# A graph layer pair on one core: the one-hot products in bf16 parts, and the ring's row copies issued by SyncE and ScalarE in turn

## The chip, the cores and the metric

The kernel runs on one core of one Trainium2 chip. The time is the device time of one execution in microseconds, and lower is better. The core has TensorE (PE, with its weight loads PEld), VectorE (DVE), ScalarE (ACT), GpSimd (POOL) and SyncE (SP), which run their own instruction streams in order and meet at semaphores. An instruction that waits holds everything behind it on its engine. That holds for DMAs too, which are issued by instructions of SP, ACT or POOL.

## The reference

```
x: (12500, 256); src, dst: 200000 edges, sorted by dst
# layer 0, K = 4 heads of R = 16
ZU     = x @ U[k]                       # (12500, 4*16)
logits = sum_r ZU[src] * ZU[dst] / 4    # one per edge and head
alpha  = softmax of the logits over the edges that share a dst
agg    = segment_sum(alpha * ZU[src], dst)
ssa    = sum_k w_k agg_k @ U_k^T
Zh     = 0.5 x + 0.5 ssa ;  DZ = Zh @ D^T ;  residual = Zh - DZ @ D
x      = layernorm(x + relu(Zh + 0.5 residual @ D - 0.05))
# layer 1: attention weights of the first 12500 edges alone
xt     = x @ W ; alpha = softmax over 4 heads of leaky_relu(<xt[src],al> + <xt[dst],ar>)
x      = layernorm(x + head-weighted sum of xt[dst], repeated for the 4 heads)
```

## The kernel before

The 12500 nodes are 98 node tiles of 128, and the 200000 sorted edges are 1563 edge tiles of 128. A **step** is one edge tile together with one node tile whose edges it holds. An edge tile that crosses into the next node tile is taken twice, so there are 1660 steps, walked in order: 52 **blocks** of B = 32 steps, each block four **groups** g0 to g3 of G = 8 steps. Block b means the block itself; its parts are named g0(b) to g3(b).

**First stage** (to about 75 us). PE projects x to Z, ACT copies it to `zf` (SBUF, f32) and SP stores it to the DRAM table `z_table`. Index tables are made besides.

**The loop over blocks** (75 to about 2200 us). For each block:

- POOL gathers the source rows: one indirect DMA per edge tile (line 558) from `z_table` into `ring`, in gather groups of 8. `ring` has 32 slots, four gather groups. Gather group q waits until the steps that use group q-4 are copied out (line 555 loads that number from the table `frees`, line 556 waits for the semaphore `copied`).
- SP copies each step's rows out of the ring into `zs` (`copy_steps`, one DMA a step, line 427). Before a group's 8 DMAs it loads 8 slot numbers (line 415) and two counts (line 421), and waits until the ring's tiles are there (`tiles_in`, line 424). After them, `landed` (lines 407 and 408) waits until the group before has landed, and adds one to `copied`. Only SP adds to `copied`, one step group at a time, in order.
- DVE makes 32 one-hot matrices of 128x128 (line 829) from the edges' node numbers, PE transposes them (1247), ACT copies the transposes out of PSUM (1459). `expand` (PE, 1258) multiplies them with `zf` to give each edge its destination's row.
- DVE's `head_products` (lines 838 and 841) give the logits. A chain of scans between DVE and PE gives the running maximum over each segment, ending with line 948, which sets `x_ready`; ACT takes the exponential (1495).
- DVE weighs the rows (`weigh`, 962), PE adds them up by the one-hots (`add_up`, 1272), ACT copies the sums (1472), DVE scans them over steps (`scan_steps`, 867), and ACT stores finished states to `acc` (`store_states`, 1449). `scan_steps` for block b-1 waits until the states of block b-2 are stored.
- Beside these, period b multiplies two node tiles of x by a matrix (PE, 1285). ACT copies the product to `xmz` (1505, `xmz_copied`) and SP stores it (461) and loads the next two tiles (450). That is inside SP's `turn(b)`, between the copies of g1(b) and g2(b): it waits for `xmz_copied` of period b-1.

Work of different blocks overlaps: while period b runs the scans for block b, it prepares the one-hots for b+1, and SP copies rows for b+1.

**The last stages** (from about 2200 us): layer 0's dense part over 14 groups of 7 node tiles (rows of x loaded by line 484, `xmz` by 487), then layer 1 with gathers of its own, both unchanged.

The order of instructions on each engine is the order in which the code is written; nothing reorders it.

Of the kernel before, what the change touches and what calls it, by code (L numbers as in the profile page):

```python
# [41 lines left out]
P = 128  # L42
N = 12500
E = 200000
D = 256
# [20 lines left out]
NSPARE = 4  # L66
AW = KR + K
# [33 lines left out]
def top(ap):  # L101

    return ap.bitcast(BF16).rearrange("p (c two) -> p c two", two=2)[:, :, 1]
# [20 lines left out]
def program(nc, x, xT, src_rows, dst_rows, u, dmat, head_w, weight, attn_l, attn_r, out):  # L124
    ctx = ExitStack()
    with ctx:
# [23 lines left out]
        zf = part((NT + 1) * KR).rearrange("p (t c) -> p t c", c=KR)  # L150
# [4 lines left out]
        at[0] = NT * D + 4 - AW * (B + 1) - 2 * B * P  # L155
        oflat = arena[:, at[0]:at[0] + 4 * S]
        onehot0 = part(B * P)
        onehotT = part(B * P).rearrange("p (j e) -> p j e", j=B)
        spare_at = at[0] - AW * (B + 1)
# [17 lines left out]
        gT = acc[:, :, :].rearrange("p t c -> p (t c)")[:, 0:GB * 512].rearrange("p (r d) -> p r d", r=GB)  # L177
        xto = sb("xto", [P, 2, T7, WW])
# [9 lines left out]
        src_all = zs_flat[:, S:2 * S].bitcast(I32).rearrange("p (g e) -> p g e", e=P)  # L188
        sslot = sb("sslot", [P, S], I32)
# [49 lines left out]
        onehot1 = (xto_flat[:, 0:(B - G) * P], xin_flat[:, 0:G * P])  # L239
        xat = [G * P]  # L240

        def hot(h, j):

            if h == 0:
                return onehot0[:, j * P:(j + 1) * P]
            return onehot1[0][:, j * P:(j + 1) * P] if j < B - G else onehot1[1][:, (j - B + G) * P:(j - B + G + 1) * P]
# [12 lines left out]
        state_a = arena[:, spare_at:spare_at + AW * (B + 1)].rearrange("p (c j) -> p c j", c=AW)  # L259
# [50 lines left out]
        x_in = [sem(f"x_in{i}") for i in range(len(xq))]  # L310
        weights_read = sem("weights_read")
# [22 lines left out]
        scale_ready, weighted = sem("scale_ready"), sem("weighted")  # L334
# [45 lines left out]
        def _(sp):  # L380
# [28 lines left out]

            def copy_steps(b, h, g, uses):  # L410
# [25 lines left out]
            for g in range(2):  # L436
                copy_steps(0, 0, g, 1)
# [14 lines left out]
            def turn(b, h, uses, store, load):  # L452

                for g in range(2):
                    copy_steps(b, h, g, uses)
# [8 lines left out]
                for g in range(2, NG):  # L464
                    copy_steps(b, h, g, uses)

            for g in range(2, NG):
                copy_steps(0, 0, g, 1)
            sp.wait_ge(prep_read, 6)
            load_tiles(0, 0)  # L470
            for g in range(NG):
                copy_steps(1, 1, g, 1)
            with nc.sync.Fori(1, NB // 2 - 2) as i:
                for h in range(2):
                    turn(2 * i + h, h, i + 1, True, True)
# [16 lines left out]
            sp.wait_ge(sums_ps, (B // Q) * (NB - 1))  # L492
            for g in (0, 1, 2, *range(6, 11)):
                load_rows(g)
# [6 lines left out]
            for g in range(3, 6):  # L501
                load_rows(g)
# [5 lines left out]
            for g in range(11, NG7):  # L508
                load_rows(g)
# [94 lines left out]
        def _(dve):  # L604
# [10 lines left out]
            V.memset(zf[:, NT, :], 0.0)  # L615
# [60 lines left out]

            dve.wait_ge(src_in, 16)
# [57 lines left out]

            dve.wait_ge(tab_ps, 3)
# [19 lines left out]
            V.tensor_copy(arow, arowf).then_inc(tab_read, 1)  # L756

# [4 lines left out]
            last.then_inc(tab_read, 1)  # L762

# [60 lines left out]
            def make_onehot(b, h, g, reused):  # L824
# [3 lines left out]
                for j in range(g * G, (g + 1) * G):  # L828
                    last = V.tensor_scalar(hot(h, j), iota_b[:, :], didx[:, h, j:j + 1], None, ALU.is_equal)  # L829
# [55 lines left out]
            def period(b, h, uses, reused=True, more=True):  # L885
# [78 lines left out]
                for g in range(NG):  # L964
                    weigh(g)
# [169 lines left out]
        def _(pe):  # L1135
# [126 lines left out]
            def add_up(b, h, q0, q1):  # L1262

                for q in range(q0, q1):
# [3 lines left out]
                    if q % 2 == 0:  # L1268

                        pe.wait_ge(weighted, NG * b + q // 2 + 1)  # L1270
# [379 lines left out]
```

## Time and profile before

| what | value |
|---|---|
| median of 3 runs | 2590.6 us (2589.74 to 2621.99) |
| the profiled execution, its own time | 2599.61 us |
| its span, first to last instruction | 2597.8 us |
| busy: PE, DVE, POOL, ACT | 75%, 65%, 66%, 44% of the span |
| first and last x_ready (line 948) of the 52 blocks | 143.1 and 2178.7 us |
| first and last gather of the loop | 75.4 and 2143.9 us |

Times of the trace are microseconds from the span's first instruction. An operation's idle time before it stands in brackets, with what ended it. SPq and POOLq are the sequencers' own instructions, which issue DMAs, load registers and wait.

### The profile page before, as it was taken

How to read it: one execution, taken by the hardware profiler on the slowest of the kernel's cores; microseconds unless marked ns; L12 is line 12 of the kernel's file. 1: busy time of each engine (PE TensorE's matmuls, PEld its weight loads, DVE VectorE, ACT ScalarE, POOL GpSimd, SP SyncE). 2: the span in 40 equal slices, each digit the busy share in tenths (PEclk: the TensorE clock that was granted, in tenths of full speed). 3: DMA queues.
4: the chain of work that ended last, by engine and by line, in shares of the span. 5: the costliest groups of instructions: out<-in, count | busy, mean ns of one | idle time of the engine just before them, and what ended most of it. 6: DMA issues, size and time to landing. Idle time of an engine off the chain costs nothing.

```text
span 2597.8 us, 51172 instructions
## 1 busy us (share of the span) xinstructions
PE 1945.1 (75%) x11921; PEld 1679.1 (65%) x11922; DVE 1686.0 (65%) x5415; ACT 1152.8 (44%) x3036; POOL 1724.2 (66%) x1832
## 2 busy tenths in 40 slices
PE   9586966869768876776876877867757767967786
PEld 9475855758657765765765766857646657646675
DVE  5465665766657577577577576575766765855767
ACT  1024344443443444354444444443544443555777
POOL 2676677777677677767777777677677772127774
PEclk8657667575675677576676675665767765979987
DMA  9322223223232233232332332223223325944544
GB/s 286 70 60 62 65 61 73 65 61 68 56 72 63 61 71 72 62 69 63 69 72 61 73 68 64 62 64 68 64 60 72 71 61 177 306 146 133 160 149 129
DMA packets 406587, 232.88 MB, mean 90 GB/s; under 512 B 284096, under 2 KB 371434, under 8 KB 406506
## 3 DMA queue, kind: packets, MB, share of 16 engines
q1 hardware_dynamic: 346666, 154.11, 21.8%
q0 software_dynamic: 59840, 77.87, 13.9%
q8 instruction: 29, 0.48, 0.1%
q14 instruction: 52, 0.43, 0.1%
HBM read 134.80 MB, written 42.55 MB: 68 GB/s over the span
## 4 chain that ended last, share of the span: by engine, by line
POOL 32%; issue 21%; PE 16%; DMA 11%; SPq 11%; DVE 6%; ACT 2%; POOLq 1%; DVEq 0%; ACTq 0%
POOL arena L558 28%; SPq L427 10%; DMA arena<-z_table,sslot 9%; PE bank L1272 3%; PE bank L1258 3%; POOL xin L597 2%; PE bank L1157 2%; POOL xTb L599 2%; PE bank L1379 2%; DMA xTb<-x_table,dst 1%; PE bank L1285 1%; POOLq L555 1%; PE bank L1383 1%; DVE xto L829 1%; DVE arena L829 1%
## 5 line engine op out<-in xcount | busy, mean ns | idle before, releaser
L558 POOL DMA_INDIRECT arena<-z_table,sslot x1563 | 1494.7, 956 | 610.9 <-issue 455.8
L1472 ACT ACTIVATE arena<-bank 128x272 f32<-128x272 f32 x416 | 274.7, 660 | 654.1 <-PE bank L1272 612.5
L838 DVE TENSOR_TENSOR xin<-arena,bank 128x512 f32<-128x512 f32 x208 | 143.1, 688 | 644.9 <-DMA arena<-arena 399.1
L1258 PE MATMUL bank<-arena 128*128 x3328 | 501.4, 317 | 0.3
L1258 PEld LDWEIGHTS bank<-arena 128*128 128x128 f32 x3328 | 491.9, 233 | 10.8 <-issue 0.9
L1449 ACT ACTIVATE acc<-xTb 128x68 f32 x1600 | 361.2, 311 | 17.5 <-issue 11.7
L867 DVE TENSOR_TENSOR_SCAN xTb<-bank,arena 128x198 f32<-128x198 f32 x612 | 273.1, 521 | 7.6 <-issue 1.2
L1272 PE MATMUL bank<-arena 128*128 128x68 f32 x1664 | 248.3, 315 | 0.0
L1272 PEld LDWEIGHTS bank<-arena 128*128 128x128 f32 x1664 | 239.8, 230 | 1.6
L1459 ACT ACTIVATE arena<-bank 128x1024 f32<-128x1024 bf16 x208 | 210.4, 1012 | 38.9 <-PE bank L1247 38.4
L1291 PE MATMUL bank<-ident,agn 128*128 128x128 f32 x52 | 24.0, 462 | 268.7 <-DVE agn L841 268.7
L1247 PE MATMUL bank<-ident_b,arena 128*128 128x128 bf16 x832 | 107.5, 311 | 111.4 <-DVE arena L829 109.4
L1272 PE MATMUL bank<-arena,xto 128*128 128x68 f32 x1248 | 189.1, 321 | 1.7 <-DVE arena L962 1.7
L1291 PEld LDWEIGHTS bank<-ident,agn 128*128 128x128 f32 x52 | 11.6, 223 | 274.0 <-DVE agn L841 274.0
L1272 PEld LDWEIGHTS bank<-arena,xto 128*128 128x128 f32 x1248 | 184.4, 235 | 1.9 <-issue 1.7
L1285 PE MATMUL bank<-mz,dspace 128*128 128x256 f32 x392 | 184.4, 620 | 0.0
L597 POOL DMA_INDIRECT xin<-x_table,src x98 | 93.4, 953 | 129.9 <-DMA x_table<-arena 100.4
L829 DVE TENSOR_SCALAR arena<-iota_b,didx 128x128 f32<-128x128 bf16 x832 | 177.5, 299 | 3.2
L1247 PEld LDWEIGHTS bank<-ident_b,arena 128*128 128x128 bf16 x832 | 80.2, 141 | 141.5 <-DVE arena L829 111.0
L841 DVE TENSOR_REDUCE agn<-xin 128x32 f32<-128x512 f32 x208 | 142.7, 686 | 7.2
L1458 ACT ACTIVATE first_col<-bank 128x1 f32<-128x1 bf16 x52 | 8.8, 169 | 299.0 <-PE bank L1247 271.9
L829 DVE TENSOR_SCALAR xto<-iota_b,didx 128x128 f32<-128x128 bf16 x624 | 131.9, 296 | 3.2
(253 smaller groups left out, 2991.5 us busy)
## 6 DMA issues: line engine op xcount, KB each, us to landing
arena<-arena SPq DMA_DIRECT2D x1660, 32.0 KB
arena<-z_table,sslot POOLq DMA_INDIRECT x1563
dspace<-in_xT SPq DMA_DIRECT2D x49, 256.0 KB
xmz_table<-agn SPq DMA_DIRECT2D x49, 256.0 KB
x_table<-arena SPq DMA_DIRECT2D x14, 896.0 KB, 4.5
arena<-in_x SPq DMA_DIRECT2D x13, 896.0 KB, 11.7
out<-arena SPq DMA_DIRECT2D x12, 896.0 KB, 4.4
xin<-in_xT SPq DMA_DIRECT2D x8, 896.0 KB, 6.1
```

Source lines behind the costliest of these rows:

```text
L427: sp.dma_start(zs[:, h, g * G + j, 0:KR], ring[:, bass.ds(slots[j], 1), :].rearrange("p a c -> p (a c)")).then_inc(gathered[h][g], 16)
L558: pool.indirect_dma_start(ring[:, e % RING, :], None, z_table, bass.IndirectOffsetOnAxis(ap=sslot[:, e:e + 1], axis=0)).then_inc(tiles_in[ ...
L597: pool.indirect_dma_start(xin[:, h, t, :], None, x1_table, bass.IndirectOffsetOnAxis(ap=src1[:, n:n + 1], axis=0)).then_inc(rows_in[h][t], 16)
L829: last = V.tensor_scalar(hot(h, j), iota_b[:, :], didx[:, h, j:j + 1], None, ALU.is_equal)
L867: part_done = V.tensor_tensor_scan(to[:, c0:c1, :].rearrange("p c j -> p (c j)"), same_row[:, 0:(c1 - c0) * (B + 1)], sums[:, c0:c1, :].re ...
L1247: last = T.transpose(tr_ps[g % 2][:, u * P:(u + 1) * P], top(hot(h, g * G + u)), ident_b[:, :])
L1258: last = T.matmul(zd_ps[g % 2][:, u * KR:(u + 1) * KR], onehotT[:, g * G + u, :], zf[:, bass.ds(tiles[u], 1), :].rearrange("p a c -> p (a ...
L1272: last = T.matmul(sum_ps[q % 2][:, (u % Q) * AW:(u % Q + 1) * AW], hot(h, u), zs[:, h, u, :], start=True, stop=True)
L1285: last = T.matmul(zd_ps[1][:, t * D:(t + 1) * D], xe[:, 1 - h, c, t * P:(t + 1) * P], mz[:, c, :], start=(c == 0), stop=(c == DC - 1))
L1449: A.activation(acc[:, bass.ds(tiles[u % G], 1), :].rearrange("p a c -> p (a c)"), state[:, :, 1 + u], ACT.Copy).then_inc(state_stored, 1)
L1459: A.activation(onehotT[:, g * G:(g + 1) * G, :].rearrange("p j e -> p (j e)"), tr_ps[g % 2][:, :], ACT.Copy).then_inc(oneT_ready, 1)
L1472: A.activation(sums[:, :, 1 + q * Q:1 + (q + 1) * Q].rearrange("p c j -> p j c"), sum_ps[q % 2][:, 0:Q * AW].rearrange("p (j c) -> p j c", ...
```

## The change

Three things change together.

1. **bf16 products.** One-hot matrices and their transposes are stored as bf16. `zf` is split into ZP = 3 bf16 parts that add up to it (`z3`: ACT copies a part, DVE subtracts it), and `expand` sums three bf16 products in PSUM in place of one f32 product. The weighed rows are split likewise: the upper half of each f32 word is used in place, DVE computes what is left (`leave_rest`, line 984 now) and once more (`leave_low`, 989 now), and `add_up` sums three bf16 products.
2. **Two engines issue the row copies.** SP issues g0 and g2 of each block, ACT issues g1 and g3 (`copy_steps_too`, lines 1523 to 1541 now), with the same loads and waits. `report` keeps all additions to `copied` on SP.
3. **Places.** Buffers move to make room, and at the start of the last stages SP loads 4 groups of x rows early where it was 8; the other rows come behind later waits.

```diff
-        zf = part((NT + 1) * KR).rearrange("p (t c) -> p t c", c=KR)
+        z3 = part((NT + 1) * ZP * KR // 2).bitcast(BF16).rearrange("p (t s c) -> p t s c", s=ZP, c=KR)
...
@@ SP
+            def report(b, h, g, uses):
+
+                if g >= 1:
+                    landed(h, g - 1, uses)
+                elif not (type(b) is int and b == 0):
+                    landed(1 - h, NG - 1, uses - 1 if h == 0 else uses)
...
                 for j in range(here):
                     sp.dma_start(zs[:, h, g * G + j, 0:KR], ring[:, bass.ds(slots[j], 1), :].rearrange("p a c -> p (a c)")
                                  ).then_inc(gathered[h][g], 16)
-                if g >= 1:
-                    landed(h, g - 1, uses)
-                elif not (start and b == 0):
-                    landed(1 - h, NG - 1, uses - 1 if h == 0 else uses)
+                report(b, h, g, uses)
...
             def turn(b, h, uses, store, load):
 
-                for g in range(2):
-                    copy_steps(b, h, g, uses)
+                copy_steps(b, h, 0, uses)
+                report(b, h, 1, uses)
                 sp.wait_ge(x_ready, b - 1)
                 load_resets(b, h)
                 if store:
...
                 if load:
                     load_tiles(b - 1, 1 - h)
-                for g in range(2, NG):
-                    copy_steps(b, h, g, uses)
+                copy_steps(b, h, 2, uses)
+                report(b, h, 3, uses)
...
-            for g in (0, 1, 2, *range(6, 11)):
+            for g in range(4):
                 load_rows(g)
...
-            for g in range(3, 6):
+            for g in range(6, 8):
                 load_rows(g)
...
-            for g in range(11, NG7):
+            for g in (4, 5, *range(8, NG7)):
                 load_rows(g)
...
@@ DVE
-                    last = V.tensor_scalar(hot(h, j), iota_b[:, :], didx[:, h, j:j + 1], None, ALU.is_equal)
+                    last = V.tensor_scalar(onehot[:, h, j, :], iota_b[:, :], didx[:, h, j:j + 1], None, ALU.is_equal)
...
-                for g in range(NG):
-                    weigh(g)
+                def leave_rest(g):
+                    js = slice(g * G, (g + 1) * G)
+                    dve.wait_ge(weighted, NG * b + g + 1)
+                    V.tensor_tensor(rest[:, js, :], zs[:, h, js, :], top(zs[:, h, js, :]), ALU.subtract).then_inc(rest_ready, 1)
+
+                def leave_low(g):
+                    js = slice(g * G, (g + 1) * G)
+                    dve.wait_ge(rest_ready, NG * b + g + 1)
+                    V.tensor_tensor(low[:, js, :], rest[:, js, :], top(rest[:, js, :]), ALU.subtract).then_inc(parts_ready, 1)
+
+                weigh(0)
+                weigh(1)
+                if not first:
+
+                    dve.wait_ge(sums_ps, (B // Q) * b)
+                leave_rest(0)
+                weigh(2)
+                leave_rest(1)
+                leave_low(0)
...
@@ PE
                 for u in range(G):
-                    last = T.matmul(zd_ps[g % 2][:, u * KR:(u + 1) * KR], onehotT[:, g * G + u, :],
-                                    zf[:, bass.ds(tiles[u], 1), :].rearrange("p a c -> p (a c)"), start=True, stop=True)
+                    for s in range(ZP):
+                        last = T.matmul(zd_ps[g % 2][:, u * KR:(u + 1) * KR], onehotT[:, g * G + u, :],
+                                        z3[:, bass.ds(tiles[u], 1), s, :].rearrange("p a c -> p (a c)"), start=(s == 0), stop=(s == ZP - 1))
...
@@ ACT
+            def copy_steps_too(b, h, g):
+
+                start = type(b) is int and b < 2
+                if not start:
+                    act.wait_ge(sums_ps, (B // Q) * (b - 2) + (B // Q // NG) * (g + 1))
...
+                    need = [act.value_load(needs[0:1, bass.ds((b * NG + g) * 2 + i, 1)], min_val=16 * G, max_val=16 * G * EG) for i in range(2)]
+                    for i in range(2):
+                        act.wait_ge(tiles_in[i], need[i])
+                    act.nop(nofuse=True)
+                here = G if not (type(b) is int and b == NB - 1) else min(G, REAL - b * B - g * G)
+                for j in range(here):
+                    act.dma_start(zs[:, h, g * G + j, 0:KR], ring[:, bass.ds(slots[j], 1), :].rearrange("p a c -> p (a c)")
+                                 ).then_inc(gathered[h][g], 16)
...
                 if more:
                     copy_onehots(b + 1, 1 - h, 1)
+                    copy_steps_too(b + 1, 1 - h, 1)
                 if states:
                     store_states(b - 2, 3)
...
                 if more:
                     copy_onehots(b + 1, 1 - h, 3)
+                    copy_steps_too(b + 1, 1 - h, 3)
                 if dense:
```

On ACT, period b before: the exponential, the transposes of g3(b+1), the copy to `xmz` (1505), the sums.

```order
L1495 ACTIVATE xin<-xin 128x128 [waits x_ready]
L1496 ACTIVATE ratio<-ratio 1x4
L1455 REGISTER_ALU
L1456 REGISTER_ALU [waits zd_ready]
L1459 ACTIVATE arena<-bank 128x1024 [waits oneT_ps]
L1504 ISA [waits xmz_ps]
L1505 ACTIVATE agn<-bank 128x512 [waits xmz_out]
```

The same place in the changed kernel. `tiles_in0,tiles_in1` is the wait for the ring's tiles of g3(b+1), and eight DMAs follow it; the copy to `xmz` is line 1589 now.

```order
L1521 ACTIVATE arena<-bank 128x1024 [waits oneT_ps]
L1527 REGISTER_ALU
L1528 ISA [waits sums_ps]
L1528 TENSOR_LOAD tspace
L1534 ISA
L1534 TENSOR_LOAD x1T
L1534 ISA x3
L1534 TENSOR_LOAD x1T
L1534 ISA x2
L1540 ISA [waits tiles_in0,tiles_in1]
L1540 DMA arena<-arena 128x64
...
L1540 DMA arena<-arena 128x64
L1588 REGISTER_ALU [waits xmz_ps]
L1589 ACTIVATE agn<-bank 128x512 [waits xmz_out]
```

The wait for the tiles of g3(b+1) and the issue of its copies now stand between the exponential of period b and the copy to `xmz` of period b.

On SP, the middle of `turn(b)` in the changed kernel, from the last copy of g0(b) to the end of g2(b). `gathered13` is the landing of g3 of the block before, `gathered00`, `gathered01` and `gathered02` are those of g0, g1 and g2 of this block.

```order
L432 DMA arena<-arena 128x64
L405 REGISTER_ALU
L405 ISA [waits gathered13]
L458 REGISTER_ALU [waits gathered00]
L445 ISA [waits x_ready]
L445 DMA xTb<-reset_rows 128x1x128
L463 ISA [waits xmz_copied]
L463 DMA xmz_table<-agn 128x2x256
...
L432 ISA [waits tiles_in0,tiles_in1]
L432 DMA arena<-arena 128x64
...
L419 ISA [waits gathered01,gathered02]
```

In the kernel before, the copies of g1(b) stood ahead of the waits for `x_ready` and `xmz_copied`, and those of g3(b) behind g2(b) on this same engine:

```order
L427 DMA arena<-arena 128x64
L407 ISA
L456 REGISTER_ALU [waits gathered00]
L443 ISA [waits x_ready]
L443 DMA xTb<-reset_rows 128x1x128
L461 ISA [waits xmz_copied]
L461 DMA xmz_table<-agn 128x2x256
```

The landing of g1(b) is added to `copied` behind the wait for `xmz_copied` of period b-1 and behind the issue of g2(b), in both kernels. The issue of g1(b) itself stood ahead of that wait on SP, and is on ACT now; SP has one group between these waits and the next turn where it had two.

## Rows read from the trace of the kernel before

**Rows 1.** The page: the span.

```profile
span 2597.8 us, 51172 instructions
```

**Rows 2.** One line each of x_ready and the gathers: durations ns, first and last start.

```profile
L948 DVE TENSOR_TENSOR xin<-bank,xin x52: 290/291/292, 143.1 to 2178.7; 128x128 f32<-128x128 f32 x52
L558 POOL DMA_INDIRECT arena<-z_table,sslot x1563: 938/945/1932, 75.4 to 2143.9; - x196
```

**Rows 3.** Waits of POOL and of SP: us in total, times, longest.

```profile
POOL arena L558 <- issue: 455.8, 1417, 2.5
POOL arena L558 <- SPq L408: 87.5, 42, 10.0
SPq L424 <- DMA arena<-z_table,sslot: 254.8, 119, 5.4
SPq L461 <- ACT agn L1505: 137.2, 24, 11.2
```

**Rows 4.** Timeline of POOL: start us, us, then the idle time before.

```profile
1028.38 1.08 POOL L558 DMA_INDIRECT arena<-z_table,sslot  x1 [0.30 <-issue]
...
1046.02 0.94 POOL L558 DMA_INDIRECT arena<-z_table,sslot  x1 [0.30 <-issue]
1047.27 0.95 POOL L558 DMA_INDIRECT arena<-z_table,sslot  x1 [0.30 <-issue]
```

**Rows 5.** Chain of waits from 1047 us: the last gather of a group until landed.

```profile
1047.27 2.39 DMA arena<-z_table,sslot
```

**Rows 6.** Timeline of POOL at the wait for the semaphore `copied`.

```profile
654.38 0.94 POOL L558 DMA_INDIRECT arena<-z_table,sslot  x1 [8.44 <-SPq L408]
```

**Rows 7.** Timeline of SP: DMAs issued, first block copies and blocks 25 and 26.

```profile
72.24 0.37 SPq L403 DMA_DIRECT2D z_table<-arena  x1
86.77 5.18 SPq L427 DMA_DIRECT2D arena<-arena  x8
...
1150.89 0.62 SPq L443 DMA_DIRECT2D xTb<-reset_rows  x1
1155.57 0.41 SPq L461 DMA_DIRECT2D xmz_table<-agn  x1
...
1159.10 32.71 SPq L427 DMA_DIRECT2D arena<-arena  x32
```

**Rows 8.** Timeline of ACT in period 22.

```profile
1026.01 1.80 ACT L1449 ACTIVATE acc<-xTb 128x68 f32 x8
...
1030.18 0.31 ACT L1495 ACTIVATE xin<-xin 128x128 f32<-128x128 f32 x1 [1.43 <-DVE xin L948]
...
1034.89 0.60 ACT L1505 ACTIVATE agn<-bank 128x512 f32<-128x512 f32 x1 [3.40 <-PE bank L1285]
```

**Rows 9.** Timeline of DVE in period 22: last head product, x_ready, weighing.

```profile
1016.07 0.69 DVE L838 TENSOR_TENSOR xin<-arena,bank 128x512 f32<-128x512 f32 x1 [5.99 <-DMA arena<-arena]
...
1029.86 0.29 DVE L948 TENSOR_TENSOR xin<-bank,xin 128x128 f32<-128x128 f32 x1
...
1036.52 2.48 DVE L962 TENSOR_TENSOR arena<-arena,bank 128x512 f32<-128x512 f32 x4
```

**Rows 10.** Timeline of PE: f32 groups of 8 steps, and eight bf16 products.

```profile
61.31 0.40 PE L1154 MATMUL bank<-ones_b 128*128 128x64 bf16 x8
...
1042.03 1.99 PE L1258 MATMUL bank<-arena 128*128 x16
...
1088.33 3.61 PE L1258 MATMUL bank<-arena 128*128 x16
```

**Rows 11.** Two windows: us, busy PE PEld DVE ACT POOL, PEclk, DMA share, GB/s.

```profile
1034.60:1051.70 17.10, 14.79 (x129) 14.45 (x127) 8.55 (x17) 7.45 (x17) 12.98 (x14) 1.00 0.35 82
...
1080.00:1100.00 20.00, 20.00 (x95) 20.00 (x96) 5.28 (x8) 3.94 (x6) 15.13 (x17) 0.50 0.25 53
```

**Rows 12.** Timeline of SP as the last stages begin.

```profile
2208.61 6.39 SPq L484 DMA_DIRECT2D arena<-in_x  x2
```

**Rows 13.** DVE from 7 to 9.5 us: one-hots in bf16, us busy, mean ns.

```profile
L651 DVE TENSOR_SCALAR arena<-iota_b,lastt 128x128 bf16<-128x128 bf16 x13 | 2.2, 245 | 0.0
```

More of the change, by code:

```diff
@@ L101, in top @@
 def top(ap):
-    return ap.bitcast(BF16).rearrange("p (c two) -> p c two", two=2)[:, :, 1]
+    return ap.bitcast(BF16).rearrange("p j (c two) -> p j c two", two=2)[:, :, :, 1]
 class Count:
@@ L675, in table_out_of_psum, with z_remainder @@
                 last.then_inc(tab_read, 1)
+            def z_remainder(s, half):
+                dve.wait_ge(z_parts, 2 * half + s + 1)
+                if s == 0:
+                    dve.wait_ge(z_out[half], 16 * T7)
+                for t in range(half * NT // 2, (half + 1) * NT // 2, T7):
+                    part = slice(t, t + T7)
+                    to = zf[:, part, :] if s == 0 else z3[:, part, ZP - 1, :]
+                    last = V.tensor_tensor(to, zf[:, part, :], z3[:, part, s, :], ALU.subtract)
+                last.then_inc(z_rest, 1)
             dve.wait_ge(src_in, 16)
@@ L962, in weigh @@
                     V.tensor_tensor(z, z, w, ALU.mult).then_inc(weighted, 1)
-                for g in range(NG):
-                    weigh(g)
+                def leave_rest(g):
[14 more added lines that the diff above has]
+                leave_low(0)
+                weigh(3)
+                leave_rest(2)
+                leave_low(1)
+                leave_rest(3)
+                leave_low(2)
+                leave_low(3)
                 dve.wait_ge(scale_ready, b + 1)
@@ L1246, in transpose_onehots @@
                 for u in range(G):
[L1247 removed]
+                    last = T.transpose(tr_ps[g % 2][:, u * P:(u + 1) * P], onehot[:, h, g * G + u, :], ident_b[:, :])
                 last.then_inc(oneT_ps, 1)
@@ L1426, in copy_z, with z_part @@
                 A.activation(zf[:, g * T7:(g + 1) * T7, :].rearrange("p t c -> p (t c)"), psum[g % 4][:, 0:T7 * KR], ACT.Copy).then_inc(zf_copied, 1)
-            for g in range(NG7):
-                copy_z(g)
+            def z_part(s, half):
+                ts = slice(half * NT // 2, (half + 1) * NT // 2)
+                if s == 1:
+                    act.wait_ge(z_rest, 2 * half + 1)
+                else:
+                    act.wait_ge(zf_copied, (half + 1) * T7)
+                A.activation(z3[:, ts, s, :], zf[:, ts, :], ACT.Copy).then_inc(z_parts, 1)
+            for g in range(8):
+                copy_z(g)
+            z_part(0, 0)
+            for g in range(8, 11):
+                copy_z(g)
+            z_part(1, 0)
+            for g in range(11, NG7):
+                copy_z(g)
+            z_part(0, 1)
+            z_part(1, 1)
             act.wait_ge(prep_read, 1)
@@ L1459, in copy_onehots @@
                 A.activation(onehotT[:, g * G:(g + 1) * G, :].rearrange("p j e -> p (j e)"), tr_ps[g % 2][:, :], ACT.Copy).then_inc(oneT_ready, 1)
+            def copy_steps_too(b, h, g):
+                start = type(b) is int and b < 2
+                if not start:
+                    act.wait_ge(sums_ps, (B // Q) * (b - 2) + (B // Q // NG) * (g + 1))
+                _, slots = nc.values_load_multi_w_load_instructions(
+                    irow[0:1, bass.ds(b * B + g * G, G)], engines=[mybir.EngineType.Activation], min_val=0, max_val=RING - 1,
+                    skip_runtime_bounds_check_because="the vector engine has made them numbers of slots")
+                if start and b == 0 and g == 0:
+                    act.wait_ge(tiles_in[0], 16 * G)
+                else:
+                    need = [act.value_load(needs[0:1, bass.ds((b * NG + g) * 2 + i, 1)], min_val=16 * G, max_val=16 * G * EG) for i in range(2)]
[6 more added lines that the diff above has]
+                                 ).then_inc(gathered[h][g], 16)
             def copy_keeps(b):
@@ L1514, in _ @@
                 copy_onehots(0, 0, g)
+            act.wait_ge(moves_ready, 1)
+            act.wait_ge(dloc_ready, 1)
+            for g in (1, 3):
+                copy_steps_too(0, 0, g)
             period(0, 0, dense=False)
```

51 lines of the change are left out of this document (29 added, 22 removed).

## The prediction, made before the changed kernel ran

> **What bounds the kernel now.** I read the page, then the waits, then the timelines. The loop over blocks is most of the span: x_ready comes 52 times from 143.1 to 2178.7 us [rows 1, 2], so a block takes 2035.6 / 51 = 39.9 us on average. Two things share that bound. One is POOL's pace. A gather takes 0.94 us and 0.30 us of issue, and gathers follow each other every 1.25 us [rows 4]; 1563 of them are 1954 us, or 37.6 us for the 30.06 tiles of a block. The waits say that POOL is otherwise held by one thing, the semaphore `copied`: 42 times, 87.5 us [rows 3]. The other is a loop of dependences. The last head product of period 22 starts at 1016.07 after waiting 5.99 us for its copied rows, x_ready starts at 1029.86, `xmz` is copied at 1034.89 to 1035.49 [rows 8, 9]; SP then stores it and copies g2 and g3 of the next block, which the next head products need. PE shifts the balance. Its clock is granted at 1.00 (2.4 GHz) in the one window shown and at 0.50 (1.2 GHz) in the other, where it has no idle time [rows 11]; 8 f32 steps take 1.99 us at the one level and 3.61 us at the other [rows 10].
>
> What the reader should keep is how close ring and copies already are. At 654.38 POOL had been idle 8.44 us because SP had not yet reported a group [rows 6]. SP waits for ring tiles 119 times and 24 times, 137.2 us, for the copy to `xmz` [rows 3].
>
> **The change part by part.** *bf16 on PE.* Eight bf16 products of 64 columns take 0.40 us at the full clock against 1.99 us for 8 f32 steps [rows 10]. At 0.05 each, 24 products are 1.2 us. `expand` and `add_up` lose 0.8 us for each of their 8 groups of a block, 6 us at the full clock. That is work between `xmz_copied` and the next head products. It would count only if PE were the last there. *One-hots.* Thirteen bf16 ones took 2.2 us, 0.17 us each [rows 13]; the four groups become perhaps 1 us shorter. *Splitting.* DVE gets 8 subtractions of 128x544 a block. Weighing, of 128x512, takes 2.48 us for four, 0.62 each [rows 9]. So 8 x 0.66 = 5.3 us more on DVE behind x_ready. All three lie beside the loop I find below, so I take them at zero; without that cover they nearly cancel.
>
> *The split of the copies.* This decides. SP is freed of two groups a block, 2 x 5.18 us of issue [rows 7] plus their register loads. ACT takes them in its own order. Its wait for the tiles of g3(b+1) stands ahead of the copy to `xmz` of period b. SP's copy of g2(b+1) stands behind the wait for `xmz_copied` of period b. POOL gathers in step order, so the tiles of g3 come after those of g2, and g2(b+1) can no longer be copied before g3(b+1) has been gathered, waited for and issued. And SP reports g1(b+1) to `copied` only behind the issue of g2(b+1).
>
> That closes a loop through the ring. Call S(b) the moment at which SP has issued g2(b). Until S(b), `copied` stops at g0(b), and POOL cannot reuse slots of tiles that g1(b) uses.
>
> 1. From S(b), POOL has some gather groups to make until the one with the last tile of g3(b+1). The ring is 32 tiles, which are 32 x 1660 / 1563 = 34 steps. If the last step of the gather group whose slots come free is step o of block b, 8 to 15, then three groups reach step o + 34 + 2 x 8.5 = o + 51, and g3(b+1) ends at step 63. So three groups suffice for o of 12 to 15 and four are needed for 8 to 11: 3.5 on average, 28 gathers at 1.25 us = 35.0 us [rows 4].
> 2. The last gather starts 2.39 us before its landing is seen [rows 5], which is 1.14 beyond its 1.25. With 0.3 us of POOL's start at the head: 1.4 us.
> 3. ACT issues 8 copies. No row shows a DMA issued by ACT. The nearest is SP's, the same instruction in the same form: 8 in 5.18 us [rows 7]. From below, a plain store's issue on SP is 0.37 us [rows 7], so 3.0 us; from above, POOL's 1.25 us for a gather [rows 4], so 10.0 us. I take 5.2 us.
> 4. The copy to `xmz`, 0.60 us [rows 8], and two semaphores: 0.8 us. PE finished its product long before.
> 5. SP: from its `xmz` store at 1155.57 to its first copy of g2 at 1159.10, with no tile to wait for, 3.5 us [rows 7]; then 5.2 us of issue gives S(b+1): 8.7 us.
>
> Sum: 35.0 + 1.4 + 5.2 + 0.8 + 8.7 = 51.1 us a block where it is 39.9: 11.2 us more. Cycles of 56 and 46 us should alternate.
>
> Is ACT at its wait in time? After S(b), head products of g2 and g3 start at about 1.3 and 2.9 us, and x_ready follows 13.8 us after the last [rows 9], at some 16 us. ACT must also wait for the tiles of g1(b+1) (up to 21 us behind S(b)), issue them (5.2), store states (1.80 [rows 8], plus loads), copy transposes and take the exponential, and load registers: about 34 us, before the tiles of g3 come at 41 (four groups) and mostly before 31 (three groups, where g1's tiles come a group earlier). DVE's weighing and splitting end near 43 us and feed PE behind the `xmz` copy at 47. Neither is on the loop.
>
> *How many cycles.* The wait for `xmz_copied` with its store is in the turns 2 to 50, 49 of them. 49 x 11.2 = 549 us. The first and last blocks stay as they are.
>
> *Start and end.* DVE's and ACT's splitting of `zf` lies beside POOL's first gathers; it may put the first head products off by about 3 us. At the end, 8 more groups of rows (3.2 us each, 6.39 for two [rows 12]) stand behind the last states and ahead of later `xmz` loads, where it was three. Those 16 us lie mostly under DVE's row work; I take 7 us. Together 10 us. The executed profile took 2599.6 us, 9 us above the median: 2599.6 + 549 + 10 = 3159 us, some 3150 on the median's scale. I say 3155.
>
> **A rule on each side.** SP spends 4 x 5.18 = 20.7 us of a 39.9 us block issuing row copies [rows 2, 7], which is a large share. The Trainium skill, DMA: Bandwidth & Descriptors, section Issuing engines are not separate DMA queues, says that initiating DMAs from several engines saves only the sequencer's time to initiate them, "which is usually small relative to the DMA itself". By that rule the split alone would neither help nor hurt, some 2600 us; here the issue is not small, and where ACT's sequencer stands is what costs.
>
> A gather was stretched from 0.94 to 1.08 us while DVE ran small operations [rows 4]. If each of the 8 subtractions stretches one by 0.14, that is 1.1 us a block; if one-hots (32 x 0.17) and subtractions (5.3) blocked POOL for their whole time, it is up to 10.7 us in a block. Only those that fall on POOL's gathering count. I take zero and put a part of it into the range. The Trainium skill, SBUF — State Buffer, section Who interferes with whom, says that a DVE operation with two SBUF inputs contends with GpSimd's reads, and that bf16 scalar operations in two-port modes block GpSimd fully. The stretched gather agrees in kind, not in size; by the full rule the time would be nearer 3400.
>
> **The rivals.** *The split frees POOL (faster).* If ACT always found its tiles ready, SP would report sooner, and POOL's 87.5 us behind `copied` [rows 3] would go: 2599.6 - 88 = 2512 us. For it: SP is busy issuing half of each block, and PE gets faster. Against it: ACT's wait is in program order, POOL delivers at its own pace, and 254.8 us of waits for tiles [rows 3] show that tiles are usually not ready early. Chance 0.07.
>
> *Only the chain of one period counts.* If the ring had room for the delay, a block would be the chain x_ready, exponential late by 5 us for g1's issue, 2 + 5.2 us for g3, 0.8 for `xmz`, 8.7 for g2, 1.3 of landing, two head products and 13 to the next x_ready: about 40 us, against POOL's 37.6. That gives 2600 to 2700 us. It turns on POOL having g3's tiles before ACT asks, which needs the report of g1 before S(b); I see none. Chance 0.13, about half of it within 2%.
>
> *A partial loop (slower, less so).* If three groups usually do, the cycle is 46 us, 6 more: some 2900 us. It decides where step o falls. Chance 0.12.
>
> *The full loop*, as above. Chance 0.65. *More than that*, by POOL blocked or a dear issue on ACT: 0.03 beyond the range.
>
> **How the numbers follow.** The issue on ACT gives -2.2 to +4.8 us a cycle, -108 to +235 us; contention 0 to some +50 likely. The full loop's own range is 3050 to 3390. The range must reach to the partial loop: 2850 to 3400. Faster by over 2% is 0.07, within 2% (about what a measurement of this kernel can tell from no change) 0.07, slower 0.86.
>
> **What would show it.** Right: POOL waits about 50 times some 10 to 20 us for SP's report; ACT's longest waits are for gathers, ahead of its DMAs; x_ready comes every 46 or 56 us; SP waits for `xmz_copied` in every turn. PE idles more, its f32 groups gone, and a bf16 `expand` group takes 1.2 us or less. Wrong: a median block near 40 us, POOL waiting under 100 us in all, or ACT's 8 copies issued in far less than 5 us.

## The result, and the profile after

The changed kernel takes 3193.42 us in the median of 10 runs (3190.45 to 3196.23). The kernel before, run beside it, takes 2603.84 us (10 runs, 2589.74 to 2621.99). The ratio is 1.2264, 95% interval 1.2231 to 1.2297: 23% slower. The forecast was 3155 us.

The page and the line of x_ready answer to [rows 1, 2]:

```profile
span 3190.1 us, 61626 instructions
POOL 3755546456545555554565464555554655313774
PEclk9555555555555555555555555555555555598998
```

```profile
L965 DVE TENSOR_TENSOR xin<-bank,xin x52: 290/291/293, 138.5 to 2774.2; 128x128 f32<-128x128 f32 x52
```

The span grew by 592.3 us. The 51 blocks between the first and the last x_ready take 2635.7 us where they took 2035.6: +600.1, or 51.7 us a block for 39.9. The start gave back 4.6 us and everything behind the last x_ready 3.2 us. So the loss is in the loop alone.

The waits of POOL, SP and ACT in the changed kernel answer to [rows 3] (us in total, times, longest):

```profile
POOL arena L560 <- SPq L406: 691.6, 55, 17.7
POOL arena L560 <- issue: 453.8, 1412, 2.2
...
SPq L429 <- DMA arena<-z_table,sslot: 298.1, 35, 11.0
...
SPq L463 <- ACT agn L1589: 1318.3, 49, 30.7
```

```profile
ACT acc L1511 <- DMA arena<-z_table,sslot: 486.9, 49, 13.5
...
ACT agn L1589 <- issue: 454.5, 34, 16.8
...
ACT agn L1589 <- DMA arena<-z_table,sslot: 108.7, 15, 10.9
```

POOL waited 87.5 us for SP's report and now waits 691.6 us: +604.1 us, as much as the blocks lost. Its gathers themselves are as before (busy 1494.7 us then, 1497.1 us now, for the same 1563). ACT waits for gathers twice a block: before group 1's copies (the 486.9 us, shown at the states behind them) and before group 3's (454.5 and 108.7 us, shown at the `xmz` copy). These sums are ACT's idle time from one ACTIVATE to the next, so they hold the register loads and the 5.1 us of issue of each group too, and not the waits alone. SP waits for `xmz_copied` in all 49 turns.

One cycle of the loop, as ACT and SP show it. S(6) is 420.6, S(7) is 479.3. First ACT's timeline:

```profile
444.61 5.13 ACTq L1540 DMA_DIRECT2D arena<-arena  x8
450.98 0.32 ACT L1511 ACTIVATE acc<-xTb 128x68 f32 x1 [12.20 <-DMA arena<-z_table,sslot]
...
453.86 0.30 ACT L1578 ACTIVATE xin<-xin 128x128 f32<-128x128 f32 x1
...
464.67 5.10 ACTq L1540 DMA_DIRECT2D arena<-arena  x8
469.90 0.60 ACT L1589 ACTIVATE agn<-bank 128x512 f32<-128x512 f32 x1 [14.75 <-issue]
```

SP's timeline, and then POOL's at the two ends of the cycle:

```profile
439.74 0.61 SPq L445 DMA_DIRECT2D xTb<-reset_rows  x1
470.66 0.41 SPq L463 DMA_DIRECT2D xmz_table<-agn  x1
...
474.17 5.11 SPq L432 DMA_DIRECT2D arena<-arena  x8
```

```profile
421.41 0.94 POOL L560 DMA_INDIRECT arena<-z_table,sslot  x1 [17.27 <-SPq L406]
...
434.38 0.95 POOL L560 DMA_INDIRECT arena<-z_table,sslot  x1 [2.01 <-issue]
...
462.10 0.94 POOL L560 DMA_INDIRECT arena<-z_table,sslot  x1 [0.30 <-issue]
...
480.11 0.94 POOL L560 DMA_INDIRECT arena<-z_table,sslot  x1 [17.07 <-SPq L406]
```

Read it as one ring of waits. POOL starts 0.8 us behind S(6), makes four gather groups, the last gather at 462.10, and then has no slot. That gather has landed 2.39 us later and ACT issues g3(7) at 464.67, 44.1 us behind S(6). The copy to `xmz` follows at 469.90, SP's store at 470.66, SP's g2(7) from 474.17 to 479.28. Only then does the report come that lets POOL go on, after 17.07 us of standing.

Over blocks 3 to 50 a cycle from S to S is 52.2 us: 22 long ones of 57.7 us and 26 short ones of 47.5 us.

### The profile page after: what moved, and what is told of

The parts are those of the page before. It is cut to its first block, busy times and chain, and to the rows that moved or that the text cites. A ratio compares the mean times of both kernels' runs of the same rounds, so it can differ in the third digit from the quotient of the medians.

```text
span 3190.1 us, 61626 instructions
## 1 busy us (share of the span) xinstructions
PE 1889.5 (59%) x15249; PEld 1468.5 (46%) x15250; DVE 1910.9 (60%) x5859; ACT 1152.6 (36%) x3040; POOL 1729.9 (54%) x1832
## 4 chain that ended last, share of the span: by engine, by line
POOL 37%; issue 21%; DMA 12%; SPq 11%; ACTq 7%; PE 6%; ACT 2%; DVE 2%; POOLq 2%; DVEq 0%
POOL arena L560 33%; DMA arena<-z_table,sslot 11%; SPq L432 8%; ACTq L1540 7%; POOL xin L599 2%; POOL xTb L601 2%; PE bank L1424 1%; PE bank L1197 1%; POOLq L557 1%; DMA xTb<-x_table,dst 1%; SPq L426 1%; SPq L420 1%; PE bank L1428 1%; ACT agn L1589 1%; SPq L463 1%
## 5 line engine op out<-in xcount | busy, mean ns | idle before, releaser
L560 POOL DMA_INDIRECT arena<-z_table,sslot x1563 | 1497.1, 958 | 1205.3 <-SPq L406 691.6
L1299 PE MATMUL bank<-arena 128*128 x4992 | 574.5, 232 | 490.9 <-ACT agn L1589 386.9
L1299 PEld LDWEIGHTS bank<-arena 128*128 128x128 bf16 x4992 | 467.2, 110 | 613.8 <-issue 520.7
L1511 ACT ACTIVATE acc<-xTb 128x68 f32 x1600 | 364.0, 309 | 509.0 <-DMA arena<-z_table,sslot 486.9
L1316 PE MATMUL bank<-xto,arena 128*128 128x68 bf16 x3328 | 308.9, 247 | 0.0
L1316 PE MATMUL bank<-arena 128*128 128x68 bf16 x1664 | 293.6, 245 | 20.0 <-ACT arena L1554 7.8
L846 DVE TENSOR_SCALAR arena<-iota_b,didx 128x128 bf16<-128x128 bf16 x1664 | 298.5, 272 | 6.5
L1287 PE MATMUL bank<-ident_b,arena 128*128 128x128 bf16 x1664 | 214.7, 310 | 138.1 <-DVE arena L846 102.3
L1316 PEld LDWEIGHTS bank<-xto,arena 128*128 128x128 bf16 x3328 | 280.9, 133 | 0.0
L1287 PEld LDWEIGHTS bank<-ident_b,arena 128*128 128x128 bf16 x1664 | 160.4, 141 | 198.2 <-DVE arena L846 173.2
L1316 PEld LDWEIGHTS bank<-arena 128*128 128x128 bf16 x1664 | 216.6, 130 | 43.7 <-ACT arena L1554 15.0
L1589 ACT ACTIVATE agn<-bank 128x512 f32<-128x512 f32 x49 | 29.3, 597 | 563.2 <-issue 454.5
L1521 ACT ACTIVATE arena<-bank 128x1024 bf16<-128x1024 bf16 x208 | 208.7, 1003 | 17.5 <-DMA arena<-z_table,sslot 12.1
L984 DVE TENSOR_TENSOR xto<-arena 128x544 f32<-128x544 f32 x208 | 149.0, 716 | 0.0
## 6 DMA issues: line engine op xcount, KB each, us to landing
arena<-in_x SPq DMA_DIRECT2D x13, 896.0 KB, 11.2
```

What stands on the lines that cost most here:

```text
L560: pool.indirect_dma_start(ring[:, e % RING, :], None, z_table, bass.IndirectOffsetOnAxis(ap=sslot[:, e:e + 1], axis=0)).then_inc(tiles_in[ ...
L846: last = V.tensor_scalar(onehot[:, h, j, :], iota_b[:, :], didx[:, h, j:j + 1], None, ALU.is_equal)
L1287: last = T.transpose(tr_ps[g % 2][:, u * P:(u + 1) * P], onehot[:, h, g * G + u, :], ident_b[:, :])
L1299: last = T.matmul(zd_ps[g % 2][:, u * KR:(u + 1) * KR], onehotT[:, g * G + u, :], z3[:, bass.ds(tiles[u], 1), s, :].rearrange("p a c -> p ...
L1316: last = T.matmul(sum_ps[q % 2][:, (u % Q) * AW:(u % Q + 1) * AW], onehot[:, h, u, :], parts[s][:, u % Q, :], start=(s == 0), stop=(s == Z ...
L1511: A.activation(acc[:, bass.ds(tiles[u % G], 1), :].rearrange("p a c -> p (a c)"), state[:, :, 1 + u], ACT.Copy).then_inc(state_stored, 1)
```

## The experiments

In the table, a block is the time from the first to the last x_ready by 51. "exp" and "xmz" are the mean times, over periods 2 to 49, from the end of x_ready to the start of the exponential and to the end of the `xmz` copy. The last column is POOL's total wait for SP's report. All are from the trace of each kernel.

| kernel | time, us | block | exp | xmz | POOL waits |
|---|---|---|---|---|---|
| before | 2603.8 | 39.9 | 0.0 | 5.0 | 87.5 |
| after | 3193.4 | 51.7 | 10.9 | 24.2 | 691.6 |
| split_only | 3330.1 | 54.5 | 7.6 | 17.5 | 801.7 |
| bf16_only | 2529.9 | 38.7 | 0.0 | 5.1 | 18.3 |
| ring64 | 2771.9 | 43.4 | 8.3 | 15.5 | 198.8 |
| g2_early | 2779.2 | 43.5 | 8.4 | 15.6 | 263.0 |
| g1_only | 2803.2 | 43.9 | 9.3 | 13.4 | 305.9 |
| g3_only | 3183.5 | 51.5 | 1.3 | 24.2 | 689.0 |
| exp_first | 3187.3 | 51.5 | 0.9 | 24.2 | 690.8 |
| ring64_exp_first | 2794.4 | 43.9 | 0.9 | 16.1 | 226.7 |
| late | 2740.8 | 42.7 | 0.9 | 5.3 | 234.5 |
| ring64_late | 2729.9 | 42.6 | 0.9 | 5.2 | 156.0 |
| bf16_xmz_late | 2863.8 | 45.2 | 0.0 | 15.1 | 373.3 |
| bf16_ring64 | 2518.4 | 38.4 | 0.0 | 5.1 | 3.4 |

Single runs, but for before and after (10 each) and bf16_only, late and bf16_ring64 (4 each). The executions of the kernel before ran from 2574 to 2638 us, so nothing is read from differences of some 50 us or less between single times. Where such kernels are compared, it is by the blocks and waits of their traces.

### Which part of the change costs

**split_only**: the f32 products of the kernel before, with the copies split as in the change.

> The split of the row copies alone, with the f32 products and one-hots of before. My theory (a loop through the ring: g3's tiles, ACT's 8 copies, the copy to xmz, SP's g2, the report of g1 to copied, POOL's next gathers) has no product in it: about 52 us a block, 3190 us, within 40. Rival, that the bf16 parts carry the cost (five more microseconds of DVE a block, twelve more weight loads for each four steps): most of the 590 us goes, 2600 to 2750 us.

Measured 3330.1 us, 137 us more than the changed kernel and 100 us above what I expected. **bf16_only**: the changed kernel with all four groups copied by SP again.

```diff
-                copy_steps(b, h, 2, uses)
-                report(b, h, 3, uses)
+                for g in range(2, NG):
+                    copy_steps(b, h, g, uses)
...
-                    copy_steps_too(b + 1, 1 - h, 1)
...
-                    copy_steps_too(b + 1, 1 - h, 3)
```

> The bf16 parts and the new places alone, all row copies on SP as before. My theory: no slower than before; PE's share of a block shrinks by 6 us or more, the 44 us blocks at the lower clock go, and POOL's pace of 37.6 us a block is left, so 2500 to 2600 us, POOL waiting for copied less than 90 us. Rival (the bf16 parts carry the cost): above 2750 us.

Measured 2529.9 us, ratio 0.9759 to the kernel before (0.9742 to 0.9777). So the split alone costs the loss, and the bf16 products with their new places are a gain of 2.4%. The gain came where it was expected: 12 of the 51 blocks before took 43.9 to 44.3 us, all of them wholly at a granted clock of 0.50, and the longest block of bf16_only takes 42.7 us. POOL's wait for reports fell from 87.5 to 18.3 us. The gain and the loss don't add up: beside the split, bf16 is worth 137 us. The trace of split_only shows where. Its long cycles are as long as in the changed kernel (58.0 us for 57.7), its short ones are 52.0 us for 47.5. In a short cycle ACT gets to group 3 late by its own work, which waits for PE's f32 sums: from the S before to group 3's first copy it is 36.0 us at least, where the changed kernel has 32.1.

### Is it the loop through the ring?

**ring64**: a ring of 64 slots; the transposes move to another buffer to make room.

```diff
-RING = 4 * G
+RING = 8 * G
...
-                if q >= 4:
-                    pool.wait_ge(copied, pool.value_load(frees[0:1, q - 4:q - 3]
+                if q >= RING // G:
+                    pool.wait_ge(copied, pool.value_load(frees[0:1, q - RING // G:q - RING // G + 1]
```

> The changed kernel with a ring of 64 slots in place of 32 (bf16 transposes moved to another buffer to make room). ACT's wait for g3's tiles ahead of the copy to xmz stays as it is. My theory: the loop needs the full ring; with 32 tiles of slack POOL runs at its own pace and a block takes 38 to 42 us, 2550 to 2700 us, POOL waiting for copied under 100 us. Rival, that ACT's waits and its issue lengthen the chain of one period whatever the ring holds: 3000 us or more, x_ready still every 50 us or so.

**g2_early**: the ring of 32, but SP copies g2(b), and so reports g1(b), ahead of its waits for `x_ready` and `xmz_copied`.

```diff
+                copy_steps(b, h, 2, uses)
                 sp.wait_ge(x_ready, b - 1)
                 load_resets(b, h)
...
-                copy_steps(b, h, 2, uses)
                 report(b, h, 3, uses)
```

> The changed kernel with one thing moved on SP: the copies of g2(b), and with them the report of g1(b), stand ahead of the waits for x_ready and xmz_copied in turn(b). Ring of 32, ACT unchanged. My theory: the loop is cut at SP; the reports of g2 and g3 still come late, which leaves some 33 to 35 us of POOL work inside a 38 us block, so 2600 to 2750 us. Rival, that ACT's place alone costs: near 3190 us.

Measured 2771.9 and 2779.2 us. Each cuts the loop at another place, one at POOL and one at SP, and they take away 422 and 414 us of the 590. ACT's order is that of the changed kernel in both. So the loop is shown. But both are above what I expected, and above the 2530 us of bf16_only: 43.4 us a block is left where bf16_only has 38.7.

**g1_only** and **g3_only**: ACT copies one group alone, SP the other three.

```diff
-                    copy_steps_too(b + 1, 1 - h, 3)      # g1_only
...
-                    copy_steps_too(b + 1, 1 - h, 1)      # g3_only
```

> ScalarE copies group 1 alone; SyncE copies groups 0, 2 and 3 and reports group 1's landing. Theory of two costs (a loop over GpSimd's gathers through ScalarE's wait for group 3, and the 5.2 us of group 1's issue ahead of the exponential): with group 3 gone from ScalarE the loop is cut and the period's own chain stays, x_ready to exponential at 6 to 10 us, about 43 us a block, 2700 to 2800 us. Theory that either group on ScalarE closes the loop: 3000 us or more.

> ScalarE copies group 3 alone; SyncE copies 0, 1 and 2. Theory of two costs: the loop S(b) to gathers of group 3 to ScalarE's copies to the xmz copy to S(b+1) is whole, so cycles of 47 and 57 us stay and the time is 3100 to 3200 us, though the exponential follows x_ready within 3 us. Theory that the sum of ScalarE's issue time (10.3 us a block) is the cost: half of the loss goes, about 2850 us.

Measured 2803.2 us, 3 us above the expected range, and 3183.5 us. With half of ACT's issue work gone, g3_only has the whole loss, and POOL's wait in it is that of the changed kernel, 689.0 us in 56 times. It is the wait for group 3's tiles that closes the loop, not the amount of issuing.

**exp_first**: group 1's copies on ACT moved behind the exponential.

```diff
                     copy_onehots(b + 1, 1 - h, 1)
-                    copy_steps_too(b + 1, 1 - h, 1)
...
                 if more:
+                    copy_steps_too(b + 1, 1 - h, 1)
                     copy_onehots(b + 1, 1 - h, 3)
```

> The changed kernel with group 1's copies moved on ScalarE from ahead of the exponential to behind it (still ahead of group 3's). Theory of the loop: what it waits for, the gathers of group 3, isn't touched, 3150 to 3220 us, while x_ready to exponential falls from 11.2 us to under 4. Theory that the period's own chain sets the time of the changed kernel: 5 to 10 us a block less, 2700 to 2950 us.

Measured 3187.3 us: ten us a block earlier with the exponential, and nothing gained. The rival of one period's chain through the exponential is out for the changed kernel. (The `xmz` copy stayed 24.2 us behind x_ready, as it waits for the gathers.)

### What is left once the loop is cut?

**ring64_exp_first**: both edits together.

> The ring of 64 slots, with group 1's copies behind the exponential. Theory of two costs: the loop is cut by the ring, and the rest of the loss (43.4 us a block against 39.9) is the exponential's 8.7 us behind x_ready, so 38 to 40.5 us a block and 2500 to 2630 us. Rival, that ScalarE's 10.3 us of issuing costs wherever it stands: 2740 to 2780 us as with the ring alone.

Measured 2794.4 us. This theory fell: the exponential came 7.4 us earlier, and the block took 43.9 us, where ring64 has 43.4. ACT's timeline in it, and PE's longest wait:

```profile
1156.85 5.11 ACTq L1540 DMA_DIRECT2D arena<-arena  x8
...
1164.20 5.11 ACTq L1540 DMA_DIRECT2D arena<-arena  x8
1169.43 0.60 ACT L1589 ACTIVATE agn<-bank 128x512 f32<-128x512 f32 x1 [6.33 <-DMA arena<-z_table,sslot]
```

```profile
PE bank L1299 <- ACT agn L1589: 463.8, 41, 14.0
```

PE's `expand` waits 463.8 us for the copy to `xmz`. The product for `xmz` lies in the accumulator `zd_ps[1]`, which `expand` of g1(b+1) needs next (line 1368 waits for `xmz_copied`). So the next suspect for the second cost was the late `xmz` copy, 16.1 us behind x_ready for 5.1, and not the late exponential.

**late**: both of ACT's groups moved behind the `xmz` copy, ahead of the sums' copies. **ring64_late**: the same with the ring of 64.

```diff
                     A.activation(xmz, zd_ps[1][:, :], ACT.Copy, bias=-ETA * LAM).then_inc(xmz_copied, 1)
+                if more:
+                    copy_steps_too(b + 1, 1 - h, 1)
+                    copy_steps_too(b + 1, 1 - h, 3)
                 copy_sums(b, first)
```

> The changed kernel (ring of 32, split copies) with both of ScalarE's groups moved behind the exponential and behind the xmz copy, ahead of the sums' copies. Theory of a place in the order: the wait for group 3's gathers no longer stands ahead of the xmz copy, so the loop from S(b) to S(b+1) is cut, and x_ready to xmz copy falls from 24.2 to about 6 us; sums(b) now wait for the gathers of group 3 of block b+1, which closes a longer loop over two blocks of about 80 to 88 us: 40 to 44 us a block, 2600 to 2800 us. Rival, that any issuing of copies on ScalarE costs as much: above 3000 us.

> The same order with the ring of 64. Theory that what is left with the ring (43.4 us a block) is the xmz copy, which comes 15.5 us behind x_ready in place of 5.0 and which frees the accumulator of the next block's group 1 expand: 39.5 to 41.5 us a block, 2560 to 2680 us. Rival, that ScalarE's 10.3 us of issuing lengthen a block wherever they stand: 2740 to 2800 us.

Measured 2740.8 us (ratio 1.0574 to before, 1.0500 to 1.0648) and 2729.9 us. Without a larger ring, the order of instructions on one engine takes back 453 us. The rest, 42.7 us a block, is read from the trace as the groups' own time ahead of the sums. ACT's timeline in late, and PE's longest wait:

```profile
1172.67 0.60 ACT L1587 ACTIVATE agn<-bank 128x512 f32<-128x512 f32 x1 [1.51 <-PE bank L1330]
1175.33 12.73 ACTq L1540 DMA_DIRECT2D arena<-arena  x16
1188.18 1.14 ACT L1554 ACTIVATE arena<-bank 128x272 f32<-128x272 f32 x2 [14.92 <-DMA arena<-z_table,sslot]
```

```profile
PE bank L1316 <- ACT arena L1554: 430.5, 50, 10.6
```

The two groups keep ACT from 1173.27 to 1188.06, 14.8 us, and the sums wait for it. 10.5 us of that are the DMAs. In the other 4.3 us, 2.1 ahead of the first group and 2.3 between the two, ACT's sequencer has the register loads and waits of a group. The larger ring changes nothing here (42.6 us), so gathers are not what is late. I had expected ring64_late at 39.5 to 41.5 us a block, which missed this wait. Its time, 2729.9 us, lies nearer to the rival's 2740 to 2800, that ACT's issuing lengthens a block wherever it stands. No run has the groups behind the sums, so a place on ACT where they cost nothing is not shown.

**bf16_xmz_late**: all copies on SP, and the `xmz` copy done 16 times over before the one that is reported.

```diff
+                    for i in range(16):
+                        A.activation(xmz, zd_ps[1][:, :], ACT.Copy, bias=-ETA * LAM).then_inc(again, 1)
+                        act.wait_ge(again, 16 * (b - 1) + i + 1)
                     A.activation(xmz, zd_ps[1][:, :], ACT.Copy, bias=-ETA * LAM).then_inc(xmz_copied, 1)
```

> All copies on SyncE, bf16 products; the xmz copy is done 16 times over ahead of the one that is reported, so it ends about 10.3 us later and ScalarE issues no DMA. Theory that a late xmz copy alone costs the 3.5 to 5 us a block left in the runs without the loop: 43 to 45 us a block against 38.75, 2740 to 2840 us. Rival, that DMA issue on two engines or its traffic costs it: 2530 to 2570 us.

Measured 2863.8 us: 10.0 us of delay at this one place, with no DMA on ACT, cost 6.5 us a block, 334 us in all, 24 us more than the top of the expected range. So a late `xmz` copy costs by itself. The rows are PE's waits:

```profile
PE bank L1299 <- DVE xin L855: 237.3, 23, 11.0
PE bank L1299 <- ACT agn L1590: 216.2, 20, 11.0
```

It costs more than the same delay in ring64 (43.4 us). Here SP's copies of two groups, g2 and g3, stand behind `xmz_copied`, where ring64 has one, and its ring has 32 slots (POOL waits 373.3 us for reports, 198.8 in ring64). Neither was tried alone, so the reason is not shown.

**bf16_ring64**: all copies on SP, ring of 64.

> All copies on SyncE, bf16 products, ring of 64. GpSimd waited 18 us in all for SyncE's reports in the bf16 kernel with a ring of 32 and is otherwise at its pace of gathers (1.29 us each), so the larger ring has little to give back: 2500 to 2535 us. Rival, that the ring still binds: under 2480 us.

Measured 2518.4 us, ratio 0.9715 to before (0.9647 to 0.9783), 11.5 us under bf16_only, whose interval overlaps. POOL's wait fell from 18.3 to 3.4 us, so the ring has nothing more to give:

```profile
POOL arena L559 <- issue: 456.2, 1422, 2.6
```

That is POOL's own pace, 0.3 us ahead of each gather.

## Why the prediction was right

**The loop.** Each term beside its measure, for the long cycle from S(6) to S(7): forecast, four gather groups and landing 1.4 + 40.0 = 41.4, measured 44.1. Of the difference, 1.7 us are one gather that stood 2.01 us on POOL's own issue (0.30 is usual), and 0.5 us the start of the gathers 0.8 us behind S. ACT's issue: 5.2, measured 5.10. `xmz` copy with its semaphores: 0.8, measured 0.89 (469.77 to 470.66). SP to the end of g2: 8.7, measured 8.6. Over all blocks, ACT's first copy of group 3 to S is 14.7 us in the mean, where the three terms gave 14.7. The mean cycle is 52.2 us for 51.1, its two kinds 57.7 (22 times) and 47.5 (26 times) for 56 and 46.

**Nearest row for an unseen thing.** No row before showed a DMA issued by ACT. The value taken from SP's row, 5.2 us, was right to 0.1 us, and both far bounds (3.0 and 10.0) lay well off it. But the register work around it was left out of the text's 5.2: in late it added 4.3 us for two groups. In the long cycles it lay under the wait for gathers.

**The short cycle** was right in size, and half by luck. The forecast had three gather groups there and nothing of ACT's own. The chain of waits of the changed kernel from 479 to 527 us shows what ended last:

```profile
498.92 2.41 DMA arena<-z_table,sslot
501.50 0.54 ACTq L1540
...
506.72 0.93 ACTq L1499
508.72 0.32 ACT acc L1511
...
511.68 0.54 ACTq L1540
```

Two gather groups (480.11 to 501.3), then ACT's copies of group 1, its states and its exponential, and then group 3 at once. "Is ACT at its wait in time?" said mostly before 31 us; it got there at 32.4. The third group's last gather starts at 508.90 us and lands some 2.4 us later, 0.4 us before ACT's first copy at 511.68, so both paths end together. In g3_only and exp_first ACT is early, and the block takes 51.5 us for 51.7, so the third group of gathers ends at almost the same moment. In split_only ACT is later still, and there the short cycles grow.

**Number of cycles and the sum.** 49 x 11.2 = 549 us was forecast for the loop, +600.1 measured: 1.1 us more for each of 49 cycles is 54, which covers the 51 us between them. *Start and end* were put at +3 and +7 and came out at -4.6 and -3.2; the loads moved in the last stages cost nothing that shows.

**The three terms at zero** (bf16, one-hots, splitting). Right in the changed kernel, as the loop hides them. Without the loop they are a gain of 63 us (bf16_only against the kernel before run beside it, 2592.48 us). The cover was named, but the text's "nearly cancel" for what lay under it was off. DVE's subtractions were near their price (0.716 us each in bf16_only for 0.66). The 0.8 us saved in each `expand` group was not: at the high clock, from which it was worked out, three of four groups got 1.1 us longer (see the end). It did no harm to the forecast, as PE is not on the loop.

**What would show it.** POOL's 55 waits of up to 17.7 us, ACT's waits for gathers, x_ready every 47 or 57 us and SP's 49 waits for `xmz_copied` are all there. One sign was wrong: a bf16 `expand` group of 1.2 us or less. PE's timeline in the changed kernel has

```profile
1024.64 1.49 PE L1299 MATMUL bank<-arena 128*128 x24
1036.18 3.16 PE L1299 MATMUL bank<-arena 128*128 x24 [10.05 <-DVE xin L855]
```

The short one is the group right behind the product for `xmz`, 49 times; the other 159 take 3.0 to 3.4 us.

**The rivals.** That the split frees POOL: out, it waits eight times as long. One period's chain: out for the changed kernel by ring64 and g2_early, which change nothing on ACT, and in its part through the exponential by exp_first. But it is what the kernels with the loop cut run at, and 40 us a block was too low, as the chain went on through `zd_ps[1]` to PE. That the issuing engine matters little is out too: the two fastest kernels issue every row copy on SP, and with the copies on two engines the time went from 2730 to 3330 us by where they stand. The Trainium skill, DMA: Bandwidth & Descriptors, section Issuing engines are not separate DMA queues, counts only the sequencer's time as what a second engine saves. These runs bear that out on the side of the saving: no kernel with two issuing engines was faster than its partner with one (3193 us for 2530 with the ring of 32, 2772 for 2518 with 64). The loss came from the order, of which the section doesn't speak, and the 2600 us that the prediction worked out by its rule for the split alone stand against 3330.1 measured.

## What to carry to other kernels

Moving DMA issues to a second engine moves their waits too. Before it, write down what stands behind the new wait on that engine, who waits for that, and whether the chain comes back to the producer of what the wait is for; if it does, a whole block's production enters the critical path. If copies must be there, put them behind the instructions that others wait for, and count their register loads; in late, where only the sums were left behind the copies, that gave back 453 of 590 us. A small copy that frees an accumulator can be such an instruction, even when its result is wanted late.

## What the runs showed of the hardware

**The clock.** PE was granted a lower clock with the bf16 products. The windows from 141 to 2100 us, before and then bf16_only (us, busy of PE, PEld, DVE, ACT and POOL, PEclk):

```profile
141.00:2100.00 1959.00, 1457.63 (x9009) 1269.94 (x9008) 1270.19 (x4149) 845.54 (x2366) 1410.79 (x1476) 0.66 0.30 66
```

```profile
141.00:2100.00 1959.00, 1423.57 (x12572) 1098.74 (x12571) 1510.91 (x4668) 862.23 (x2425) 1448.27 (x1508) 0.56 0.31 67
```

The granted clock went from 0.66 to 0.56, and to 0.53 in the changed kernel, near 0.50, the level of 1.2 GHz. PE was busy for 34 us less in these 1959 us, 28.1 us a block for 29.7, where the expectation for bf16_only had 6 us less or more than that. Whether a less busy PE is the reason for the lower clock, no run tests.

**bf16 groups that don't follow the clock.** Eight f32 steps of `expand` take 3.61 us at 0.50 and 1.99 us at 1.00 [rows 10]. The 24 bf16 products that replace them take 3.0 to 3.4 us at either level, in three groups of four: in bf16_only 24 such groups lie wholly at 1.00, at 3.10 to 3.26 us, and 104 wholly at 0.50, at 3.03 to 3.35 us. Only the group right behind the product for `xmz` is faster, 1.49 us at 0.50 and 0.94 to 1.31 us at 1.00. One of each from bf16_only, and the window of the second, with PEclk 1.00:

```profile
1266.87 1.24 PE L1298 MATMUL bank<-arena 128*128 x24
1268.89 3.12 PE L1298 MATMUL bank<-arena 128*128 x24 [0.78 <-issue]
```

```profile
1268.90:1272.00 3.10, 3.10 (x24) 2.27 (x24) 3.00 (x8) 0.00 (x0) 2.19 (x3) 1.00 0.66 188
```

So in these groups bf16 saves some 0.45 us at the low level and costs 1.1 us at the high one, where 0.8 us of saving was forecast. What holds them at 0.13 us a product stays open. `add_up` has no such hold: 12 of its bf16 products, 4 steps, take 0.68 us at 0.50, where the 8 f32 ones took 1.71 us at 0.50 and 0.90 at 1.00.

**Gathers beside DVE.** DVE's busy time in those windows, which hold 1476 and 1508 instructions of POOL, rose by 241 us, and a gather took 964 ns in the mean in bf16_only for 956 before: 12 us over 1563 gathers. So the contention that the prediction bounded at 10.7 us a block is some 0.2 us by these means, and of the blocking by which it gave a time nearer 3400 us nothing is seen.

**Issue on two engines.** One row copy takes ACT 0.54 us and SP 0.51 us of issue, one after the other every 0.65 us on either (changed kernel, 474 to 527 us).
